# Hash indices released per hash length, and gathers of a half batch ordered by hash length

**Profile.** The page is one execution under the profiler, slowest core; times in us unless marked ns, Lnnn a source line. Parts: engine busy times, 40 slices in busy tenths (PEclk is TensorE's granted clock), DMA queues, the critical chain, the costliest instruction groups (busy, mean ns, idle before and its releaser), DMA issues.

```text
span 436.8 us, 4953 instructions
## 1 busy us (share of the span) xinstructions
PE 324.6 (74%) x1739; PEld 167.5 (38%) x1741; DVE 233.5 (53%) x684; ACT 179.5 (41%) x292; POOL 77.7 (18%) x87
## 2 busy tenths in 40 slices
PE   3150834667678557397159999999979999999996
PEld 3030312513266422263023333443434455365664
DVE  1386044898278716877355777685791010434411
ACT  0001423036423623045046576566658735626522
POOL 2777777760000300004000000000000000000000
PEclk9999999565958855888557999999999968979969
DMA  5511111100001997209993000000000000000000
GB/s 142 135 28 24 28 27 26 27 15 0 1 2 53 242 158 201 45 29 225 180 221 54 2 0 2 2 1 2 2 0 2 0 2 0 2 13 2 13 12 14
DMA packets 25497, 21.08 MB, mean 48 GB/s; under 512 B 4840, under 2 KB 21564, under 8 KB 25404
## 3 DMA queue, kind: packets, MB, share of 16 engines
q1 hardware_dynamic: 23424, 18.65, 20.7%
q0 software_dynamic: 2048, 2.10, 2.5%
HBM read 12.36 MB, written 8.39 MB: 48 GB/s over the span
## 4 chain that ended last, share of the span: by engine, by line
PE 52%; DVE 17%; DMA 10%; POOL 7%; ACT 6%; issue 6%; SPq 0%; another core or an unknown queue 0%; DVEq 0%; ACTq 0%; POOLq 0%
PE ps L1188 8%; POOL prob L417 7%; PE ps L1222 6%; PE ps L1164 5%; DMA bias<-skewed 5%; PE ps L1321 4%; DMA skewed<-prob 4%; PE ps L1305 3%; PE ps L1330 3%; PE ps L1100 3%; PE ps L995 2%; PE ps L1203 2%; ACT prob L444 2%; PE ps L1194 2%; PE ps L1259 1%
## 5 line engine op out<-in xcount | busy, mean ns | idle before, releaser
L444 ACT ACTIVATE prob<-ps 128x512 f32<-128x512 f32 (+1 forms) x144 | 78.2, 570 | 63.8 <-PE ps L1188 44.7
L417 POOL DMA_INDIRECT prob<-in_table,idx x64 | 62.7, 979 | 26.3 <-issue 19.2
L1164 PE MATMUL ps<-kst,qst 96*128 96x512 bf16 x128 | 43.7, 431 | 20.2 <-DVE mx L882 8.4
L876 DVE TENSOR_REDUCE mx<-ps 128x1 f32<-128x96 f32 (+6 forms) x56 | 36.7, 655 | 33.4 <-PE ps L1164 33.4
L1188 PE MATMUL ps<-qst,kst 102*128 102x512 bf16 (+9 forms) x232 | 50.4, 300 | 1.1 <-ACT prob L444 0.8
L878 DVE TENSOR_REDUCE mx<-ps 128x1 f32<-128x864 f32 (+6 forms) x56 | 36.3, 648 | 20.2 <-DMA bias<-skewed 20.0
L1222 PE MATMUL ps<-prob,vt 128*32 128x512 f32 x256 | 34.9, 618 | 0.0
L1164 PEld LDWEIGHTS ps<-kst,qst 96*128 96x128 bf16 x128 | 11.2, 106 | 45.8 <-DVE mx L882 18.2
L444 ACT ACTIVATE bias<-ps,fbi,fsc 128x512 f32<-128x512 f32 x24 | 18.5, 775 | 20.0 <-PE ps L1305 18.1
L444 ACT ACT_TABLE_LOAD x9 | 11.5, 1283 | 36.7 <-DVE sc L718 36.6
L435 POOL COPY bias<-prob 64x1024 f32<-64x1024 f32 x8 | 8.3, 1038 | 100.4 <-ACT prob L444 100.1
(11 more groups left out here) (214 smaller groups left out, 503.6 us busy)
## 6 DMA issues: line engine op xcount, KB each, us to landing
skewed<-prob SPq DMA_DIRECT2D x4, 1536.0 KB, 11.3
bias<-skewed SPq DMA_DIRECT2D x8, 512.0 KB, 8.3
query_key_parts<-part SPq DMA_DIRECT2D x6, 256.0 KB, 2.1
qst<-query_key_parts SPq DMA_DIRECT2D x12, 128.0 KB, 5.6
kst<-query_key_parts SPq DMA_DIRECT2D x12, 128.0 KB, 6.0
prob<-in_table,idx POOLq DMA_INDIRECT x64, 2.4
w<-in_w SPq DMA_DIRECT2D x1, 576.0 KB, 12.9
bias<-in_x SPq DMA_DIRECT2D x1, 544.0 KB
```

The lines of the kernel that those rows point to most:

```text
L417: pool.indirect_dma_start(emb[:, n, k, :], None, a["table"], bass.IndirectOffsetOnAxis(ap=idx[:, k, n:n + 1].bitcast(U32), axis=0)).then_i ...
L444: nc.scalar.activation(out, in_, func, **kw).then_inc(sem(done), 1)
L876: v.tensor_reduce(mx[:, b, n, h, 0:1], s1024[:, 0:lo], AX.X, ALU.max)
L1164: last = mm(bank[max_bank(u) + 2 * (i % 2) + a_], qst[0:NP6, b, h, n * P:(n + 1) * P], kst[0:NP6, b, h, a_ * 512:(a_ + 1) * 512], start=Tr ...
```

**Starting point.**

| What | us |
| --- | --- |
| median of 3 runs (lowest, highest) | 438.06 (437.84, 438.21) |
| the profiled execution's own time | 438.31 |
| its span | 436.8 |
| busy: PE, DVE, ACT, POOL in the span | 324.6, 233.5, 179.5, 77.7 |
| GpSimd's 64 gathers: busy, idle before them | 62.7, 26.3 |

**Task.**

```python
WINDOWS, BASE, HASH_MOD = (2, 4, 8, 16), 257, 1024

def _rolling_hashes(chars):
    hs = []
    for w in WINDOWS:
        acc, p = zeros_like(c), 1
        for j in range(w):
            acc = acc + _shift_right(c, j) * p
            p = p * BASE % HASH_MOD
        hs.append(acc % HASH_MOD)
    return stack(hs, axis=2)

byte_emb = emb_byte[chars]
hidx = _rolling_hashes(chars)
scale_embeds = stack([hash_tables[s][hidx[:, :, s]] for s in range(4)], axis=2)
q = byte_emb @ Wq + bq
scores = einsum('bte,btse->bts', q, scale_embeds) / sqrt(E)
w = softmax(scores, axis=-1)
hash_feat = einsum('bts,btse->bte', w, scale_embeds)
# then a causal convolution, a hidden layer, a gated scan, an MLP;
# h + attention(layernorm(h)); h + experts(layernorm(h))
```

**Change tried.** Each hash length gets a PSUM bank of its own (banks 4 to 7 in place of bank 1), and TensorE signals after its two matmuls. VectorE copies and masks each length as it comes and releases its indices. GpSimd waits, in the first half batch, for one length at a time, and in every half batch issues the four tiles of the first length, then those of the second, and so on, where it went through the four lengths of a tile before the next tile. Each half batch's semaphore still counts the same 16 gathers.

```diff
--- before.py
+++ after.py
@@ -411,12 +411,14 @@
             after(nc.gpsimd.memset(hfT[:, :, 0:KC - 1], 0.0), "pool_set", 1)
             after(nc.gpsimd.memset(hfT[:, :, KC - 2 + T:KC - 1 + T], 0.0), "pool_set", 2)
             after(nc.gpsimd.memset(carry[:, 0:1], 0.0), "pool_set", 3)
-            pool.wait_ge(sem("idx"), 1)
-            for n in range(B * NT):
+            for i in range(B * NC):
                 for k in range(NW):
-                    pool.indirect_dma_start(emb[:, n, k, :], None, a["table"],
-                                            bass.IndirectOffsetOnAxis(ap=idx[:, k, n:n + 1].bitcast(U32), axis=0)
-                                            ).then_inc(sem(f"gathered{n // TC}"), 16)
+                    if not i:
+                        pool.wait_ge(sem("idx"), k + 1)
+                    for n in range(i * TC, (i + 1) * TC):
+                        pool.indirect_dma_start(emb[:, n, k, :], None, a["table"],
+                                                bass.IndirectOffsetOnAxis(ap=idx[:, k, n:n + 1].bitcast(U32), axis=0)
+                                                ).then_inc(sem(f"gathered{i}"), 16)
             after(nc.gpsimd.memset(lnT[E:P, :], 0.0), "lnT_zero", 1)
             after(nc.gpsimd.memset(vt[:, :, :, :, HD:32], 0.0), "vt_zero", 1)
             after(nc.gpsimd.memset(vt[:, :, :, :, HD:HD + 1], 1.0), "st_set", 1)
@@ -647,11 +649,11 @@
             dve.wait_ge(sem("xcol_set"), 1)
             v.tensor_copy(xcol[:, :, 1:NT + 1], bank[0][:, 0:B * NT].rearrange("p (b n) -> p b n", b=B)
                           ).then_inc(sem("xcol"), 1)
-            dve.wait_ge(sem("pe_hash"), 1)
-            link(v.tensor_copy(hi32[:].rearrange("p k n -> p (k n)"), bank[1][:, 0:NW * B * NT]))
             for k in range(NW):
-                last = v.tensor_scalar(idx[:, k, :], hi32[:, k, :], MOD - 1, k * MOD, ALU.bitwise_and, ALU.bitwise_or)
-            last.then_inc(sem("idx"), 1)
+                dve.wait_ge(sem("pe_hash"), k + 1)
+                link(v.tensor_copy(hi32[:, k, :], bank[4 + k][:, 0:B * NT]))
+                v.tensor_scalar(idx[:, k, :], hi32[:, k, :], MOD - 1, k * MOD, ALU.bitwise_and, ALU.bitwise_or
+                                ).then_inc(sem("idx"), 1)
             link(v.memset(states, 0.0))
 
             dve.wait_ge(sem("ld_oh"), 32)
@@ -1001,10 +1003,9 @@
             pe.wait_ge(sem("ld_band"), 16)
             pe.wait_ge(sem("xcol"), 1)
             for k in range(NW):
-                o = bank[1][:, k * B * NT:(k + 1) * B * NT].rearrange("p (b n) -> p b n", b=B)
+                o = bank[4 + k][:, 0:B * NT].rearrange("p (b n) -> p b n", b=B)
                 mm(o, band[:, 0, k, :], xcol[:, :, 1:NT + 1], start=True, stop=False)
-                last = mm(o, band[:, 1, k, :], xcol[:, :, 0:NT], start=False, stop=True)
-            last.then_inc(sem("pe_hash"), 1)
+                mm(o, band[:, 1, k, :], xcol[:, :, 0:NT], start=False, stop=True).then_inc(sem("pe_hash"), 1)
 
             pe.wait_ge(sem("ld_emb"), 32)
             mm(bank[2][0:V, 0:H + E], emb3[:, 0:V], emb3[:, V:V + H + E], start=True, stop=True)
```

**Forecast.** VectorE's second half batch was taken to be bound by the first gather's start plus a fixed-length gather train. 438.06 - 2.85 (earlier start) + 0.25 (stretched gathers) gave 435.5 us, range 434.4 to 437.0.

**After the run.** The edit saved 0.68% of the run time.

The changed kernel took 436.12 us (median of 20 runs, 431.86 to 442.10); the kernel before took 439.15 us in 20 runs beside them (434.72 to 445.85). The ratio is 0.9932, with a 95% interval of 0.9904 to 0.9961: about 3.0 us less, between 1.7 and 4.2. The ratios in this document leave out executions more than 1.5% above the fastest of their kernel; the medians don't. The profiled execution has a span of 432.1 us (436.8 before), but single executions of either kernel lie several microseconds apart, so the pair of profiles is read for where things start, not for the total.

A forecast was written before the change was run, and what follows sets the result against it.

The forecast's parts named there:

- The forecast of the start: First gather, after two hash matmuls instead of eight, starts near 7.45 us instead of 10.31: 2.85 us earlier.
- The forecast that the order of the gathers is worth nothing: Within a half batch the same 16 gathers remain, so their order removes nothing more.
- The term for stretched gathers: VectorE's 0.91 us memset, now wholly inside the gather train, may stretch gathers: 0.25 us off the gain.
- The forecast that the rest shifts whole: After the second half batch's start, the chain through VectorE, TensorE and ScalarE should shift whole.
- The fear on the other side: After 82 us more matmuls at low clock, gathers stretch more: 3 us lost, 438.5 us; chance of slower 0.04.

The follow-up runs named there:

- the run with the old order: Changed kernel with gathers going tile by tile again, indices still released one hash length at a time; 436.52 us, ratio 0.996 to the kernel before.
- the late start: Changed kernel, but GpSimd waits for VectorE's first comparison of the tokens before the first gather; 443.29 us, ratio 1.0118 to the kernel before.

**Why the prediction was right.**

The main cause is the early start. GpSimd's back-to-back train of gathers sets when VectorE can begin the second half batch (the second group of 16 gathers), and it now starts after two hash matmuls in place of eight: at 7.43 us in place of 10.31. With only that taken away (GpSimd waits for all four lengths, banks and order kept) the first gather started at 10.08 us, VectorE's second half batch at 54.03 us in place of 51.42, and the ratio to the kernel before went from 0.993 (0.990 to 0.996) back to 0.998 (0.994 to 1.003), an interval that includes 1. The two intervals overlap a little, so the times don't exclude that the banks, the copies or the order bring a small part. With the first gather put 9.35 us later the second half batch started 7.92 us later, the third and the fourth 7.88 us, and the kernel took about 8.2 us more than the changed one (ratio to the kernel before 1.012, 1.004 to 1.020).

- The forecast of the start, 2.85 us earlier by the durations of the old matmuls and masks, held: 2.88 us (10.31 to 7.43).
- The forecast that the order of the gathers is worth nothing held for the train. With VectorE's comparisons left out, 32 gathers took 38.92 us in the new order and 39.04 us in the old. With the comparisons in place one run in the old order had looked slower (its second half batch started at 52.62 us against 51.42); its hash matmuls had started 0.39 us later, and its comparisons had caught the 8th gather and not the 9th.
- The term for stretched gathers was mis-sized and put on the wrong operation: 0.25 us, because of VectorE's memset, which cost nothing (the gather beside it took 0.94 us). The train grew by 0.79 us, through VectorE's two comparisons of tokens, which held each gather that started inside them (0.14 us or more after their start) until 0.8 us after their end; so the train is not of fixed length, as the forecast had it. A train that starts earlier meets the comparisons one or two gathers further on, so what is won is a whole number of gathers ahead of the comparison, less its own delay: two gathers of 1.25 us, less 0.25 us. How many fit is a matter of phase: in the run with the old order the train started 0.38 us later, one gather fewer fitted, and of the lead at the second half batch 0.90 us was left.
- The forecast that the rest shifts whole fits the times, but not the two profiles of before and after. There the second half batch started 2.10 us earlier, the third 0.40 us (TensorE at the lower clock, 0.50 of full speed against 0.92 between 53 and 82 us, in that execution), the fourth 1.37 us. At the fourth the end of the train counts again: GpSimd's memsets behind it hold VectorE, and they started 1.64 us earlier. A later train can miss that hold: with GpSimd waiting for all four lengths the memsets started at 93.93 us, behind VectorE's small operations, and the fourth half batch started at 97.44 us, 0.66 us earlier than in the changed kernel. The medians of 20 runs differ by 3.0 us (1.7 to 4.2), close to the 2.6 us forecast; with one term a third of its size and the rest not shifted whole in these profiles, that closeness is in part luck. How much of the gain each of the two places brings isn't settled: with the memsets moved ahead the hold was gone in the trace, but the ratio of that run, 0.993, is that of the changed kernel.
- The fear on the other side, more matmuls at the low clock and gathers that stretch more, was seen: two groups of matmuls took 4.00 us in place of 2.19 in the profile of the changed kernel, and as long in three of its edits, the late start among them. The medians still came out 3.0 us lower, so it didn't turn the outcome.

What the Trainium skill says of the hold, in SBUF — State Buffer, under "Who interferes with whom": VectorE and GpSimd share one pair of ports; an operation of VectorE in a mode that uses both its pairs contends with GpSimd, and whichever starts first has the shared pair for its whole length; an operation with at most one SBUF input outside those modes, as a plain memset is, doesn't contend. The trace agrees for the memset (gathers of 0.94 us beside it). The hold beside the comparison with a scalar (a gather of 1.61 us that ends 0.82 us after it) fits if that comparison ran in such a mode, which no run here shows. The same section of the Trainium skill says that an operation with two SBUF inputs contends with a GpSimd instruction that reads SBUF, and takes it, as an inference, that it doesn't hold up the writing of DMA descriptors. Here such a comparison held a gather, whose row indices lie in SBUF, for 2.33 us: a gather isn't covered by the inference, and whether its reading is what was held no run here shows.

**What to carry to other kernels.**

Where one engine issues a long train of equal requests, release its first input alone and at once: the start of the train moves the start of the work that waits for it, and the order within a group that is awaited as a whole cost the train nothing here. Before pricing such a train as start plus fixed length, look for what interrupts it, and count how many requests fit ahead of the interruption. An engine's work behind the train moves with it and can hold others, as the memsets did, or miss them when it comes later still, so look there for gains and losses far from the change.

**What the hardware showed that was not expected.**

- A gather that started 0.27 us or more inside VectorE's comparison of two SBUF tiles (4 x 2048, 2.28 us) ended 0.81 to 0.83 us after it in all six profiles: 2.33 us in the changed kernel, 2.83 us with the old order, 0.94 us alone. One that started 0.03 us after the comparison's start was not held (0.94 us, kernel before). The comparison with a scalar held gathers in the same way (1.61 us in the changed kernel, 1.96 us with the old order); a memset of VectorE of 1.76 us did not (0.94 us).
- The hold goes the other way as well: three small VectorE operations beside GpSimd's memsets took 0.97, 0.98 and 0.23 us in the changed kernel, and 0.33, 0.17 and 0.17 us when the memsets had gone ahead.
- Single executions of one kernel lay up to 14 us apart (434.24 to 448.37 in 29 executions of the kernel before), so that a shift of 2 us is told by the start of an instruction in the trace rather than by one time.
